# The orders of four engines' steps laid out anew in a metaformer block on eight cores, with the fillers of TensorE placed elsewhere

### What is the reference?

```python
x = x + conv(_ln_c(x))                       # normalization over channels; then, per batch:
    xm = mean(xp, axis=3)                    # mean over time
    q, k = xm @ Wq.T + bq, xm @ Wk.T         # 8 heads of 32 frequencies
    w = softmax(einsum('bhcd,bhed->bhce', qh, kh)); wv = w @ values
    y = wv * sigmoid(relu(mean(wv) @ W1.T) @ W2.T)
t = tokens(x); t = t + ffn(_ln_t(t))         # ffn: 8 experts, all computed, then weighed
    w = softmax(mean(x, axis=0) @ Wr + br)   # mean over the 4 batches
    h = relu(bn1(einsum('bfd,edh->bfeh', x, W1) + b1))
    h = relu(bn2(einsum('bfeh,ehk->bfek', h, W2) + b2))
    y = einsum('bfeh,ehd->bfed', h, Wo) + bo
    out = einsum('bfed,fe->bfd', y, w)
```

### What does the change do?

Every list of `PLAN` but a few gets new places; operations, buffers, waits and the transfers' order on the queue stay as they are. The fillers go from 88 to 76. The number of real steps ahead of the first `layer1` on TensorE stays 23. The diff, cut to the lists that matter for what follows:

```diff
-    "busy": (0, 1, 2, 3, 4, 5, 6, 7, 8, 9, 10, 11, 12, 13, 14, 15, 16, 17, 18, 19, 20, 21, 22, 23, 24, 26, 27, 28, 29,
-        30, 31, 32, 33, 34, 36, 37, 38, 39, 41, 42, 43, 44, 45, 46, 47, 48, 49, 52, 54, 55, 56, 57, 61, 64, 65, 66,
-        67, 68, 69, 71, 72, 76, 78, 79, 80, 81, 82, 83, 85, 86, 89, 90, 91, 92, 94, 95, 96, 97, 99, 100, 101, 102,
-        103, 106, 107, 108, 109, 110),
-    "sum": (25, 35, 50, 51, 53, 73, 98, 117, 124, 132, 136, 139, 154, 162, 174, 179, 182),
-    "wr_mean": (40,),
-    "proj": (58, 127, 160, 198),
-    "key_rows": (59, 135, 177, 211),
-    "weights_T": (60, 63, 70, 74),
-    "scores": (62, 130, 175, 201),
+    "busy": (0, 1, 2, 3, 4, 5, 6, 7, 8, 9, 10, 11, 12, 13, 14, 15, 16, 17, 18, 19, 20, 21, 22, 23, 24, 25, 26, 27,
+        28, 29, 30, 31, 32, 33, 34, 35, 37, 38, 39, 40, 41, 42, 43, 44, 45, 46, 47, 48, 49, 52, 53, 54, 55, 56, 57,
+        58, 62, 63, 64, 72, 73, 74, 75, 76, 77, 79, 81, 82, 83, 84, 85, 91, 92, 93, 94, 95),
+    "sum": (36, 51, 59, 60, 61, 90, 98, 109, 111, 122, 127, 131, 143, 151, 158, 165, 166),
+    "wr_mean": (50,),
+    "proj": (65, 116, 148, 186),
+    "key_rows": (69, 123, 163, 196),
+    "weights_T": (66, 67, 70, 71),
+    "scores": (68, 119, 156, 192),
...
-    "x1_T": (93, 104, 153, 158, 193, 196, 226, 229),
-    "xn_T": (105, 118, 163, 164, 202, 203, 236, 237),
+    "x1_T": (89, 97, 141, 144, 184, 185, 211, 213),
+    "xn_T": (96, 114, 150, 152, 190, 191, 228, 233),
...
-    "route_T": (239,),
-    "route_parts": (240, 241),
-    "spread": (244, 245, 247, 248),
-    "layer3_stored": (252, 254, 255, 260, 261, 265, 268, 270, 274, 275, 282, 283, 289, 290, 296, 298, 303, 307, 321,
-        322, 324, 325, 327, 334, 341, 342, 343, 345, 346, 349, 350, 354, 357, 358, 360, 361),
+    "route_T": (224,),
+    "route_parts": (225, 226),
+    "spread": (229, 231, 232, 235),
+    "layer3_stored": (239, 244, 251, 252, 253, 264, 265, 266, 274, 275, 277, 278, 283, 284, 289, 294, 295, 296, 307,
+        308, 309, 317, 318, 321, 329, 330, 337, 338, 339, 342, 343, 344, 346, 347, 350, 351),
...
-    "stats": (0, 1, 2, 3, 5, 6, 7, 8, None, 10, 11, 12, None, 13, 15, 16, 24, 25, 26, 28, 38, 39, 41, 42, 45, 47, 48,
-        52, 56, 58, 59, 60, 61, 64, 65, 67, 68, 70, 74, 75, 76, 79, 81, 82, 83, 87, 88, 90, 96, 97, 100, 101, 102,
-        104, 105, 110, 114, 116, 117, 118, 122, 124, 125, 126),
+    "stats": (0, 1, 2, 3, 4, 6, 7, 8, None, 9, 10, 12, None, 15, 17, 18, 24, 25, 26, 28, 37, 39, 40, 42, 43, 44, 52,
+        53, 55, 57, 58, 59, 62, 63, 64, 65, 66, 72, 73, 74, 75, 76, 79, 82, 85, 88, 92, 94, 95, 99, 100, 101, 102,
+        107, 111, 112, 113, 117, 118, 119, 120, 121, 125, 126),
...
-    "x1": (46, 50, 106, 108, 140, 141, 159, 160),
-    "norm_t": (49, 55, 111, 143, 162),
-    "xn_low": (53, 66, 119, 120, 147, 148, 167, 168),
+    "x1": (46, 49, 105, 106, 140, 141, 159, 160),
+    "norm_t": (48, 68, 109, 143, 161),
+    "xn_low": (51, 81, 116, 129, 145, 146, 171, 172),
...
-    "stored_low_odd": (174, 180, 186, 189, 192, 199, 207, 213, 219, 225, 242, 245, 247, 262, 263, 266, 270, 275),
+    "stored_low_odd": (178, 185, 190, 199, 203, 210, 212, 225, 226, 237, 242, 247, 255, 262, 269, 272, 273, 277),
...
-    "add_experts": (205, 208, 243, 244, 268, 269, 278, 280),
+    "add_experts": (219, 220, 248, 249, 274, 278, 279, 280),
...
-    "root_t": (26, 30, 75, 112, 143),
-    "xn_rest": (27, 37, 79, 115, 147),
-    "xn_copy": (29, 39, 81, 82, 117, 118, 151, 152),
+    "root_t": (25, 30, 74, 111, 140),
+    "xn_rest": (27, 43, 79, 114, 148),
+    "xn_copy": (28, 49, 80, 84, 116, 117, 159, 160),
...
-    "route_exp": (149,),
-    "route_copy": (153,),
+    "route_exp": (146,),
+    "route_copy": (150,),
...
-    "weigh_stored": (43, 44, 45, 48, 49, 50, 52, 53, 55, 56, 58, 59, 60, 63, 64, 65, 67, 68, 70, 71, 72, 74, 75, 76,
-        77, 79, 80, 81, 82, 83, 84, 85, 87, 88, 90, 91),
+    "weigh_stored": (43, 44, 46, 47, 48, 49, 52, 53, 54, 55, 56, 58, 59, 60, 62, 65, 66, 67, 68, 71, 72, 74, 75, 77,
+        78, 79, 80, 82, 83, 85, 86, 87, 88, 89, 90, 91),
...
```

More of the change, by code:

```diff
@@ L87 @@
-    "proj": (58, 127, 160, 198),
-    "key_rows": (59, 135, 177, 211),
-    "weights_T": (60, 63, 70, 74),
-    "scores": (62, 130, 175, 201),
[L91 to L94, removed]
-    "x1_T": (93, 104, 153, 158, 193, 196, 226, 229),
-    "xn_T": (105, 118, 163, 164, 202, 203, 236, 237),
[3 rows of a table removed]
-    "logits": (113, 168, 206, 232),
[3 rows of a table removed]
-    "logits_T": (120, 173, 209, 234),
-    "route_T": (239,),
@@ L106 @@
-    "route_parts": (240, 241),
-    "spread": (244, 245, 247, 248),
-    "layer3_stored": (252, 254, 255, 260, 261, 265, 268, 270, 274, 275, 282, 283, 289, 290, 296, 298, 303, 307, 321,
-        322, 324, 325, 327, 334, 341, 342, 343, 345, 346, 349, 350, 354, 357, 358, 360, 361),
-    "layer3": (None,) * 36 + (256, 259, 262, 263, 269, 277, 279, 284, 294, 295, 299, 302, 304, 308, 311, 314, 317,
-        320, 323, 331, 337, 347, 348, 352, 355, 362, 363, 364),
-    "stats": (0, 1, 2, 3, 5, 6, 7, 8, None, 10, 11, 12, None, 13, 15, 16, 24, 25, 26, 28, 38, 39, 41, 42, 45, 47, 48,
-        52, 56, 58, 59, 60, 61, 64, 65, 67, 68, 70, 74, 75, 76, 79, 81, 82, 83, 87, 88, 90, 96, 97, 100, 101, 102,
-        104, 105, 110, 114, 116, 117, 118, 122, 124, 125, 126),
@@ L115 @@
-    "var": (4, 9, 14, 19, 20, 29, 44, 54, 62, 69, 78, 84, 93, 103, 113, 121, 128),
-    "wr_centre": (17,),
-    "prm_var": (18,),
+    "busy": (0, 1, 2, 3, 4, 5, 6, 7, 8, 9, 10, 11, 12, 13, 14, 15, 16, 17, 18, 19, 20, 21, 22, 23, 24, 25, 26, 27,
+        28, 29, 30, 31, 32, 33, 34, 35, 37, 38, 39, 40, 41, 42, 43, 44, 45, 46, 47, 48, 49, 52, 53, 54, 55, 56, 57,
+        58, 62, 63, 64, 72, 73, 74, 75, 76, 77, 79, 81, 82, 83, 84, 85, 91, 92, 93, 94, 95),
+    "sum": (36, 51, 59, 60, 61, 90, 98, 109, 111, 122, 127, 131, 143, 151, 158, 165, 166),
@@ new lines @@
+    "wr_mean": (50,),
[3 more added lines that the diff above has]
+    "scores": (68, 119, 156, 192),
+    "se1": (78, 128, 167, 200),
+    "se2": (80, 130, 169, 201),
+    "attn_T": (86, 133, 173, 204),
+    "values": (87, 88, 137, 138, 178, 181, 207, 209),
+    "x1_T": (89, 97, 141, 144, 184, 185, 211, 213),
+    "xn_T": (96, 114, 150, 152, 190, 191, 228, 233),
[3 rows of a table added]
+    "logits": (101, 157, 193, 215),
[3 rows of a table added]
+    "logits_T": (106, 159, 194, 217),
@@ new lines @@
+    "route_T": (224,),
[3 more added lines that the diff above has]
+        308, 309, 317, 318, 321, 329, 330, 337, 338, 339, 342, 343, 344, 346, 347, 350, 351),
+    "layer3": (None,) * 36 + (241, 245, 247, 257, 258, 263, 267, 268, 273, 282, 290, 291, 292, 300, 301, 302, 314,
+        315, 316, 322, 327, 328, 331, 336, 345, 348, 349, 352),
+    "stats": (0, 1, 2, 3, 4, 6, 7, 8, None, 9, 10, 12, None, 15, 17, 18, 24, 25, 26, 28, 37, 39, 40, 42, 43, 44, 52,
+        53, 55, 57, 58, 59, 62, 63, 64, 65, 66, 72, 73, 74, 75, 76, 79, 82, 85, 88, 92, 94, 95, 99, 100, 101, 102,
+        107, 111, 112, 113, 117, 118, 119, 120, 121, 125, 126),
@@ L118 @@
+    "var": (5, 11, 13, 19, 20, 30, 45, 56, 61, 67, 80, 86, 96, 104, 114, 122, 127),
+    "wr_centre": (14,),
+    "prm_var": (16,),
     "newton": (21, 22),
-    "centre": (23, 72, 109, 137),
+    "centre": (23, 70, 108, 136),
     "k_copy": (27, 77, 115, 144),
[L121 to L126, removed]
@@ L127 @@
-    "x1": (46, 50, 106, 108, 140, 141, 159, 160),
-    "norm_t": (49, 55, 111, 143, 162),
-    "xn_low": (53, 66, 119, 120, 147, 148, 167, 168),
[4 rows of a table removed]
-    "logits_add": (73, 129, 150, 164),
-    "low_bo": (161,),
-    "route_shift": (165,),
-    "route_share": (166,),
-    "route_low": (170, 171),
-    "stored_low_odd": (174, 180, 186, 189, 192, 199, 207, 213, 219, 225, 242, 245, 247, 262, 263, 266, 270, 275),
-    "weigh": (None,) * 36 + (176, 177, 181, 182, 188, 193, 195, 200, 202, 209, 214, 215, 220, 224, 227, 230, 233, 236,
-        239, 246, 250, 252, 256, 259, 265, 271, 274, 277),
@@ L142 @@
-    "low2": (None,) * 36 + (178, 179, 183, 184, 190, 196, 198, 203, 206, 212, 217, 218, 222, 226, 229, 232, 235, 238,
-        241, 248, 253, 255, 258, 261, 267, 273, 276, 279),
-    "add_experts": (205, 208, 243, 244, 268, 269, 278, 280),
+    "top": (31, 32, 83, 84, 124, 130, 147, 148),
+    "low_weights": (29, 33, 47, 50),
+    "gate_sum": (34, 35, 89, 90, 131, 132, 152, 153),
+    "se_in": (36, 91, 133, 154),
+    "se_relu": (38, 93, 135, 155),
+    "gate": (41, 97, 137, 157),
+    "x1": (46, 49, 105, 106, 140, 141, 159, 160),
@@ new lines @@
+    "norm_t": (48, 68, 109, 143, 161),
+    "xn_low": (51, 81, 116, 129, 145, 146, 171, 172),
[4 rows of a table added]
+    "logits_add": (71, 128, 149, 163),
+    "low_bo": (151,),
+    "route_shift": (164,),
+    "route_share": (166,),
+    "route_low": (167, 168),
+    "stored_low_odd": (178, 185, 190, 199, 203, 210, 212, 225, 226, 237, 242, 247, 255, 262, 269, 272, 273, 277),
```

(56 more changed lines are left out.)

### What does the profiler show before the change?

The page is one execution under the profiler, slowest core; times in us unless marked ns, Lnnn a source line. Parts: engine busy times, 40 slices in busy tenths (PEclk is TensorE's granted clock), DMA queues, the critical chain, the costliest instruction groups (busy, mean ns, idle before and its releaser), DMA issues.

```text
span 246.0 us, 5049 instructions; the slowest of 8 cores (240.7 to 246.0 us)
## 1 busy us (share of the span) xinstructions
PE 229.0 (93%) x1651; PEld 179.4 (73%) x1651; DVE 199.5 (81%) x508; ACT 168.3 (68%) x423; POOL 141.4 (57%) x190
## 2 busy tenths in 40 slices
PE   8498999999999999999999989799999999399994
PEld 8487879866777886778767765576877777388883
DVE  0676889999998999477554964998999899989883
ACT  2168881588697699968999898564765656157740
POOL 4236432267565646722426445999999999652520
PEclk9979999999999999999999999999999999989999
DMA  7999999806969191000200006940020000100022
GB/s 223 267 310 320 241 331 352 296 23 199 308 199 304 44 288 35 3 0 3 89 0 3 1 0 114 267 128 14 0 86 2 0 0 1 63 25 0 1 85 85
DMA packets 7489, 28.95 MB, mean 118 GB/s; under 512 B 976, under 2 KB 1064, under 8 KB 5544
## 3 DMA queue, kind: packets, MB, share of 16 engines
q1 hardware_dynamic: 7464, 28.64, 37.7%
HBM read 26.51 MB, written 2.13 MB: 116 GB/s over the span
## 4 chain that ended last, share of the span: by engine, by line
PE 60%; DVE 21%; DMA 7%; ACT 6%; issue 4%; SPq 1%; ACTq 0%; DVEq 0%
DMA table_sb<-table 7%; PE ps L746 5%; PE ps L725 5%; PE ps L841 5%; PE ps L749 5%; DVE bn L1159 5%; PE ps L728 4%; PE ps L747 4%; PE ps L726 4%; DVE stored_lo L1324 4%; PE ps L854 3%; PE ps L785 3%; PE ps L780 2%; DVE ps L1331 2%; DVE h_lo L1338 2%
## 5 line engine op out<-in xcount | busy, mean ns | idle before, releaser
L699 POOL TENSOR_TENSOR h<-h,w_buf 128x512 f32<-128x512 f32 x36 | 48.2, 1371 | 4.5 <-ACT w_buf L1120 4.5
L1159 DVE BATCH_NORM_STATS2 bn<-ring 128x6 f32<-128x256 f32 x124 | 43.1, 411 | 8.7 <-DMA ring<-x_pos 8.5
L692 POOL TENSOR_TENSOR h_lo<-h_raw,h_hi 128x512 fp32r<-128x512 f32 x18 | 23.1, 1282 | 26.8 <-ACT h_hi L1077 26.8
L1079 ACT ACTIVATE h_hi<-ps 128x512 fp32r<-128x512 f32 x46 | 27.5, 598 | 14.2 <-PE ps L749 10.3
L1319 DVE SCALAR_TENSOR_TENSOR h_lo<-ps,h_hi 128x512 fp32r<-128x512 f32 x46 | 31.2, 681 | 5.4 <-ACT h_hi L1079 5.1
L703 POOL TENSOR_TENSOR stored_lo<-h,stored_hi 128x512 fp32r<-128x512 f32 x18 | 25.6, 1423 | 15.0 <-ACT stored_hi L1096 14.9
L1096 ACT ACTIVATE stored_hi<-h 128x512 fp32r<-128x512 f32 x36 | 22.4, 632 | 13.2 <-PE ps L785 8.2
L1324 DVE TENSOR_TENSOR stored_lo<-h,stored_hi 128x512 fp32r<-128x512 f32 x18 | 26.2, 1454 | 4.3 <-ACT stored_hi L1096 4.3
L1089 ACT ACTIVATE h<-ps,prm 128x512 f32<-128x512 f32 x36 | 24.5, 687 | 6.2 <-PE ps L749 5.7
L725 PE MATMUL ps<-xn_hi,w_hi 128*128 128x512 f32 x64 | 27.8, 434 | 0.9 <-DVE h_lo L1319 0.9
L746 PE MATMUL ps<-h_hi,w_hi 128*128 128x512 f32 x64 | 28.1, 440 | 0.1
(11 more groups left out here) (159 smaller groups left out, 506.0 us busy)
## 6 DMA issues: line engine op xcount, KB each, us to landing
ring<-x_pos SPq DMA_DIRECT2D x15, 1024.0 KB, 7.2
w_buf<-route_rows SPq DMA_DIRECT2D x12, 256.0 KB, 8.4
x<-x_chan SPq DMA_DIRECT2D x4, 512.0 KB, 11.1
x_own<-x_own_in SPq DMA_DIRECT2D x4, 512.0 KB, 12.9
out<-x SPq DMA_DIRECT2D x8, 256.0 KB, 2.1
ring<-x_pos SPq DMA_DIRECT2D x2, 512.0 KB, 13.9
w_T_sb<-w_T SPq DMA_DIRECT2D x2, 512.0 KB, 15.6
wqk_sb<-wqk_T SPq DMA_DIRECT2D x1, 512.0 KB, 17.3
```

The costliest lines, as they stand in the source:

```text
L699: pool.tensor_tensor(h2[a][:], h2[a][:], w_buf[:, e, columns(j)], ALU.mult).then_inc(stored_weighed, 1)
L1159: op = dve.bn_stats(bn6[:, n % 2, h], chunk_view(k)[:, h].rearrange("p c j -> p (c j)"))
```

### How fast was the old version?

| | before |
|---|---|
| time, median of 3 runs | 244.13 us (243.47 to 244.14) |
| span of the profiled execution, slowest core | 246.0 us (cores: 240.7 to 246.0) |
| TensorE busy | 229.0 us, 93% |
| VectorE busy | 199.5 us, 81% |
| ScalarE busy | 168.3 us, 68% |
| GpSimd busy | 141.4 us, 57% |
| filler instructions on TensorE | 176 (88 fillers), 26.5 us |
| the chain that ended last, by engine | TensorE 60%, VectorE 21%, DMA 7%, ScalarE 6% |

### What did the forecast say?

TensorE was taken to carry the kernel from the expert layers on, with the order of VectorE, ScalarE and GpSimd deciding its start and stops. Terms -1.3 - 1.6 - 1.9 + 1.0 = -3.8 us gave 240.3 us, range 236.5 to 246.0.

### What happened to the run time?

The kernel now needs 1.7% more time.

The changed kernel takes 248.07 us (median of 4 executions, 247.02 to 248.36) against 243.89 us for the kernel before (4 executions, 243.47 to 244.14): ratio 1.0169, 95% interval 1.0142 to 1.0196. It is slower by 1.7%, and the prediction, 240.3 us, missed in direction too.

What follows compares the result with a forecast made beforehand.

Steps and rivals of the forecast that it cites:

- The router step: At the router, ScalarE's 1.64 us normalization of the last batch moves behind the exponential, so GpSimd's weighing starts earlier: 1.6 us saved.
- The earlier start of the layers: Before the expert layers, 1.31 us of VectorE statistics leave the gap between the first x1's halves: layers begin 1.3 us sooner.
- TensorE's wait of 3.8 us at 207 us: Near 207 us, TensorE waits for VectorE's low parts; spreading them in twos at most saves half, 1.9 us.
- The end: At the kernel's end, three final additions close VectorE's order in a row, three stores behind them: about 1 us lost.
- The rival that the prediction named: Late, full VectorE and GpSimd let nothing move; later last-batch transposes cost 2 to 3 us: 247 us; slower given 0.22.
- Its other half: The last batch's later transposes hold up its first layer for 2 to 3 us.

### Why was the prediction wrong?

**The main cause of the slowdown: a collision of VectorE with GpSimd on the router's path.** The new order put GpSimd's normalization, its split of Wo and a low part over the three small copies by which VectorE hands the routes to TensorE. The copies took 3.90 us on every core instead of 0.40. TensorE waited 3.3 us for them, and on seven of eight cores its granted clock then fell, on the slowest to 0.50, which is 1.2 of 2.4 GHz, for some 6 us. With the split of Wo alone put back to its old place the kernel took 244.0 us instead of 248.1; with the places left and only the copies written as sums along an axis of one element, 243.7 us. The whole slowdown hangs on these copies. From the copies to VectorE's last addition of an output the standstill alone costs 3.0 us: 93.5 us on the one core whose clock stayed, against 90.5 us without the collision. The fallen clock adds up to 2.8 us more, by core. With TensorE kept busy through the wait the kernel took 246.9 us, 1.2 us less, and in the execution that was profiled all eight cores took 93.5 to 93.6 us at full clock; the others were longer, with a lower clock at a place that is not known, so what share of the 4.2 us is the clock's stays open. The Trainium skill, page "SBUF — State Buffer", section "Who interferes with whom", states that a VectorE copy in a mode using two ports and a GpSimd instruction hold a shared pair of ports in turn, so that the later one "fully blocks", and that a reduction on this chip never does. By that rule the copies end where GpSimd's instructions end and the sums pass; the trace agrees (0.37, 2.40 and 1.30 us of copies, each ending within 0.1 us of a GpSimd instruction, against 0.47 us for three sums).

**The router step, predicted at 1.6 us, was right up to the copies and failed at them.** The prediction said that GpSimd, with the routes at hand earlier because ScalarE no longer normalizes the last batch ahead of the router's exponential, starts its weighing earlier by that much. The time from the first matmul of the layers to the copies was 96.9 to 97.1 us before and 95.5 to 96.5 us after, a gain of 0.4 to 1.6 us. But the step took VectorE's work on the routes at its old durations and did not look at what GpSimd would do beside it. GpSimd's first weighing came later, not earlier: counted from that first matmul it started after 101.4 to 101.5 us in the kernel before, after 103.0 to 105.9 us in the changed one, and after 100.0 to 102.0 us with the split put back.

**The earlier start of the layers, predicted at 1.3 us, did not come.** The prediction moved 1.31 us of statistics out from between the two halves of the first x1 and let the layers begin sooner by that much. The statistics did leave that place, but from the start of the first half to the first matmul of layer 1 it still took 7.4 us on every core (7.38 to 7.39 before, 7.36 to 7.38 after). In their place VectorE now does a low part of the weights (0.68 us), and the first instruction of the reciprocal root, 0.14 us before, took 1.01 us on every core. It started 0.06 us behind GpSimd's `pick` and ended 0.02 us behind it. VectorE in the kernel before (core 3), then VectorE and GpSimd in the changed kernel (core 5):

```profile
44.85 0.14 DVE L556 TENSOR_TENSOR newton_t<-guess_t 128x4 f32<-128x4 f32 x1
```

```profile
45.63 1.01 DVE L555 TENSOR_TENSOR newton_t<-guess_t 128x4 f32<-128x4 f32 x1
```

```profile
45.57 1.05 POOL L673 TENSOR_TENSOR pick<-rstd,table_sb 128x512 f32<-128x512 f32 x1 [0.18 <-POOL rstd L551]
```

So this step too seems to have run into GpSimd; that is read from the timelines and was not tried. The first matmul of layer 1 came at 49.1 instead of 49.6 us (mean of eight cores), but single cores lie between 47.6 and 51.3 us, so these 0.5 us are within their scatter.

**TensorE's wait of 3.8 us at 207 us in the kernel before, of which 1.9 us were to be saved, was misread.** The "5.67 us of low parts in a row" in VectorE's order that it was put down to is one instruction; the list of places of the kernel before never has more than two stored low parts next to each other (262 and 263). The timeline of the kernel before, VectorE, core 3:

```profile
206.99 5.73 DVE L1324 TENSOR_TENSOR stored_lo<-h,stored_hi 128x512 fp32r<-128x512 f32 x1
```

On the seven other cores of that execution no stored low part takes over 1.78 us, and TensorE is busy for all of 192 to 216 us; core 0:

```profile
192.00:216.00 24.00, 24.00 (x105) 19.02 (x104) 23.05 (x34) 15.24 (x26) 24.00 (x19) 1.00 0.06 23
```

So this term was an event of one core in that execution (it needed 97.1 us from the copies to the last addition, the seven others 91.7 to 91.8), not a standing cost that the median of 243.9 us had to hold. The page of the profile before showed it: its span of 246.0 us is longer than any of the timed executions (243.47 to 244.14 us). How often the event comes is not known. In 16 of 25 later executions of the kernel before, one to three cores took 245.7 to 248.5 us and the others 239.7 to 243.8, but none of these was traced. In the traces of the changed order and its variants no stored low part takes over 1.85 us, too few to say that the new order avoids the event. A row without a count is one instruction; its duration should have been held against the usual one of its kind.

**The end, predicted to give 1.0 us back, cost nothing.** From the start of the last addition to the end of the span the cores took 3.1 to 3.6 us before and 3.1 to 3.2 us after.

**What the new order is worth without the collision.** From the copies to the last addition it needs 90.5 us instead of 91.7 where nothing else is waited for, 1.2 us less. With the split put back the eight cores reached their last addition at 236.8 us in the mean, the seven cores of the kernel before without the 5.73 us at 238.5 us. The slowest core does not show it: three cores waited 1.9 to 2.8 us for the transfer of the routes, a fourth reached the copies only at 148.0 us (the others at 143.4 to 145.8), and the time, 244.0 us, is that of the kernel before within its interval. Why the transfer takes longer on some cores was not tried. The rival that the prediction named (full VectorE and GpSimd letting nothing move, 247 us) came near the time by another road: from 168 to 192 us both were less full than before (21.28 and 21.55 us of 24 against 22.01 and 24.00). Its other half, the last batch's later transposes, left no price that shows: with these in their new places and the copies as sums the kernel took 243.7 us. That the time fell near 247 us was luck.

### What carries over to other kernels?

When an order is laid out anew, look at which GpSimd instruction will lie over each VectorE copy on the critical path: a copy of 0.19 us cost up to 2.4 us here, each one the rest of a GpSimd instruction. Move the GpSimd step, or write the copy as an operation that does not stop, as the sum over one element did. Before a long wait in a profile becomes a term of a sum, look at the other cores and at the duration of one instruction.

### What did the runs show of the hardware?

- The price of the clock varies between cores with the same wait. After 3.3 us of idle TensorE one core of the changed kernel kept 1.00 and seven fell, to means of 0.93 (four cores) or 0.86 (three) over 144 to 168 us; 0.93 costs 1.3 to 1.6 us, 0.86 costs 2.7 to 2.8 us from the copies to the last addition (94.8 to 95.1 and 96.2 to 96.3 against 93.5).
- VectorE can stand still for longer than one GpSimd instruction. During most of the 5.73 us above GpSimd went on without a gap, core 3 of the kernel before:

```profile
205.93 2.58 POOL L699 TENSOR_TENSOR h<-h,w_buf 128x512 f32<-128x512 f32 x2
208.44 1.30 POOL L703 TENSOR_TENSOR stored_lo<-h,stored_hi 128x512 fp32r<-128x512 f32 x1
209.67 2.51 POOL L699 TENSOR_TENSOR h<-h,w_buf 128x512 f32<-128x512 f32 x2
```

 The Trainium skill, page "SBUF — State Buffer", section "Who interferes with whom", states that a VectorE operation with two inputs in SBUF, as this one has, contends with a GpSimd operation that reads there, and that the ports which the two share are an exclusive lock. Going by that, it would have waited for one GpSimd instruction. Here it lasted through the ends of at least four and ended at 212.72 us, 0.54 us after the last one of GpSimd's row (209.67 + 2.51 = 212.18 us), and the measurement decides. With the split of Wo late in the kernel before, core 1 showed the same at the same instruction: it ended at 217.85 us, 0.56 us after the last of such a row (214.82 + 2.47 = 217.29 us). No core of the changed kernel's first profile shows it. That the same ports were the cause is inferred from the two timelines and was not tried.
